# Re-laying 20 loads of the matrix A so that each partition gets 8 KB in one piece

### What is the reference?

```python
A1 = alpha * A; A1[i, i] += 1 - alpha
x = layernorm(x + relu((A1 / A1.sum(axis=1)) @ x @ W.T + b))                            # L0
x = layernorm(x + x @ W_self + (A @ x / max(A.sum(axis=1), 1)) @ W_neigh)               # L1
for _ in range(3): v = mlp(A @ u, uv weights); u = mlp(A @ v, vu weights)
x = layernorm(x + v)                                                                    # L2, u starts as x
x = layernorm(x + (A / A.sum(1)) @ x @ W_in + (A.T / A.sum(0)) @ x @ W_out)             # L3
```

### Which lines change?

The host makes one more array, `a_rows`, with the 20 half rows in the order of `SUMS`, [20, 128, 2048], so that each sum load is 1 MB in one piece in HBM, and each partition's 8 KB too. What lands in SBUF is the same, number for number. Nothing else differs: the order, the buffers, the waits and the ACT sum stay.

```diff
-def adj_resnorm(nc, x, xt, at_blocks, a_blocks, small_first, small_later, out):
+def adj_resnorm(nc, x, xt, at_blocks, a_blocks, a_rows, small_first, small_later, out):
...
                 if v >= NV:
-                    row, j = SUMS[v - NV]
-                    rows = a_blocks[HALF:, row][:, :, j * CH:(j + 1) * CH].rearrange("g p f -> p g f")
-                    sp.dma_start(land[:, RAW[v], :].rearrange("p (g f) -> p g f", f=CH), rows).then_inc(raw_in[RAW[v]], 16)
+                    sp.dma_start(land[:, RAW[v], :], a_rows[v - NV]).then_inc(raw_in[RAW[v]], 16)
                     continue
...
+    wide = adj.reshape(NCH, GJ, P, 2, GW)
+    rows_d = give("a_rows", np.stack([wide[row, j, :, 1] for row, j in SUMS]))
...
-    adj_resnorm(nc, x_d, xt_d, at_d, a_d, first_d, later_d, out)
+    adj_resnorm(nc, x_d, xt_d, at_d, a_d, rows_d, first_d, later_d, out)
```

### What did one profiled run look like?

How to read it: one execution, slowest core, us unless ns; L and a number is a source line. 1 busy time by engine, 2 the same in 40 slices (tenths; PEclk the granted TensorE clock), 3 DMA queues, 4 the chain that set the end, 5 groups by cost and what they waited for, 6 DMA issues and landing times.

```text
span 1780.7 us, 19648 instructions
## 1 busy us (share of the span) xinstructions
PE 1739.1 (98%) x7824; PEld 1416.0 (80%) x7824; DVE 1219.6 (68%) x1263; ACT 1003.6 (56%) x1240; POOL 0.2 (0%) x4
## 2 busy tenths in 40 slices
PE   9989898999999999999999999999999999999998
PEld 4477777888878888888888887888888888888886
DVE  6978777985584545654575456555488667899995
ACT  1356665855565545654475445554465546667774
POOL 0000000000000000000000000000000000000000
PEclk9999999999999999999999999999999999999999
DMA  9988889735573646665665457465566657999994
GB/s 376 347 263 292 300 281 311 282 123 208 206 290 122 233 166 237 236 223 181 222 248 213 168 225 258 153 233 216 211 220 241 231 211 300 370 363 351 382 386 159
DMA packets 75210, 446.79 MB, mean 251 GB/s; under 512 B 7152, under 2 KB 11376, under 8 KB 24304
## 3 DMA queue, kind: packets, MB, share of 16 engines
q1 hardware_dynamic: 70896, 443.45, 68.0%
q10 hardware_dynamic: 4224, 2.10, 0.4%
HBM read 443.42 MB, written 2.10 MB: 250 GB/s over the span
## 4 chain that ended last, share of the span: by engine, by line
PE 69%; DVE 1%; ACT 1%; DMA 0%; issue 0%; ACTq 0%
PE ps_main L1071 14%; PE ps_main L1073 14%; PE ps_main L1072 14%; PE ps_part L1073 6%; PE ps_part L1072 6%; PE ps_part L1071 6%; PE ps_rows L1087 3%; PE ps_h L1081 1%; PE ps_h L1082 1%; PE ps_h L1083 1%; DVE pool L1061 1%; ACT pool L736 0%; PE ps_h L1071 0%; PE ps_h L1073 0%; PE ps_h L1072 0%; PE ps_h L1119 0%
## 5 line engine op out<-in xcount | busy, mean ns | idle before, releaser
L1061 DVE TENSOR_TENSOR pool<-land,pool 128x2048 fp32r<-128x2048 f32 x377 | 859.7, 2289 | 369.6 <-ACT pool L736 329.1
L736 ACT CAST pool<-land 128x2048 fp32r<-128x2048 f32 x313 | 598.9, 1914 | 383.2 <-PE ps_part L1073 200.9
L1071 PE MATMUL ps_main<-pool,x_hi 128*128 128x512 f32 x1476 | 585.7, 397 | 26.0 <-DVE pool L1061 21.6
L1072 PE MATMUL ps_main<-pool,x_hi 128*128 128x512 f32 x1476 | 576.7, 391 | 0.0
L1073 PE MATMUL ps_main<-pool,x_lo 128*128 128x512 f32 x1476 | 576.6, 391 | 0.0
L1071 PEld LDWEIGHTS ps_main<-pool,x_hi 128*128 128x128 f32 x1476 | 278.8, 189 | 87.7 <-issue 21.6
L1073 PEld LDWEIGHTS ps_main<-pool,x_lo 128*128 128x128 f32 x1476 | 278.3, 189 | 58.5
L1072 PEld LDWEIGHTS ps_main<-pool,x_hi 128*128 128x128 f32 x1476 | 278.9, 189 | 57.0 <-issue 1.4
L1071 PE MATMUL ps_part<-pool,x_hi 128*128 128x512 f32 x712 | 279.9, 393 | 0.0
L1073 PE MATMUL ps_part<-pool,x_lo 128*128 128x512 f32 x712 | 277.2, 389 | 0.0
L1072 PE MATMUL ps_part<-pool,x_hi 128*128 128x512 f32 x712 | 277.1, 389 | 0.0
(11 more groups left out here) (115 smaller groups left out, 901.4 us busy)
## 6 DMA issues: line engine op xcount, KB each, us to landing
land<-in_at SPq DMA_DIRECT2D x333, 1024.0 KB, 4.9
land<-in_a SPq DMA_DIRECT2D x84, 1024.0 KB, 6.1
x_res<-in_x SPq DMA_DIRECT2D x8, 256.0 KB, 11.4
out<-h ACTq DMA_DIRECT2D x8, 256.0 KB, 5.4
land<-in_at SPq DMA_DIRECT2D x4, 256.0 KB, 5.4
agg<-in_xt SPq DMA_DIRECT2D x4, 256.0 KB, 17.5
h<-in_xt SPq DMA_DIRECT2D x4, 256.0 KB, 15.2
later_t<-in_later SPq DMA_DIRECT2D x1, 771.0 KB, 7.0
```

The lines of the kernel that those rows point to most:

```text
L736: nc.scalar.copy(pool[:, HI[v], :], loaded(v)).then_inc(act_groups, 1)
L1061: nc.vector.tensor_tensor(pool[:, RAW[v], :], loaded(v), pool[:, HI[v], :].bitcast(F32), ALU.subtract).then_inc(lo_done, 1)
L1071: nc.tensor.matmul(bank[:, :], tile(hi, jt), block_hi, start=t.first and j == 0, stop=False)
L1072: nc.tensor.matmul(bank[:, :], tile(hi, jt), block_lo, start=False, stop=False)
```

### What were the times without the change?

| what | value |
|---|---|
| time, median of 3 runs | 1787.71 us (1785.62 to 1789.43) |
| the profiled execution's own time | 1782.51 us |
| its span, first to last instruction | 1780.7 us |
| PE busy | 1739.1 us (98%) |
| DVE, ACT busy | 1219.6 us (68%), 1003.6 us (56%) |
| mean granted TensorE clock | 0.994 |
| DMA | 446.79 MB, mean 251 GB/s |

### What happened to the run time?

Faster: a run takes 1.3% less time than it did.

The changed kernel takes 1763.47 us (median of 4 runs, 1760.8 to 1765.63) against 1787.06 us before (1785.62 to 1789.43): a ratio of 0.9866, 95% interval 0.9846 to 0.9886, 23.6 us won. The forecast was 1764.7 us, 23.0 us won.

The account below looks back on a forecast made before the run. PE running dry behind late sum loads, 128 to 312 us, was taken as the bound. Stalls 16.4 us plus clock 6.6 us made 23.0 us: 1787.7 to 1764.7 us, range 1757 to 1778.

Parts of the forecast that it names:

- The price: Sum load, issue to ACT's start: falls from 7.85 to a cell's 4.88 us alone, from 5.84 to 2.47 queued.
- At 134.70: PE stall of 5.88 us behind late sum loads: goes whole, 5.9 us won.
- At 187.25: PE stall of 6.09 us at row 5's first sum: PE starts 4.5 us earlier, 1.6 us stay.
- At 277.86: PE stall of 5.30 us near row 7's first sum: 2.6 us go, 2.7 stay.
- at 243.20: PE stall of 1.78 us, DVE waiting for ACT's square root: taken as gone, 1.8 us.
- the small ones: Five short PE stalls at the ends of rows 3 and 5, 4.85 us together: 3.2 us stay.
- The clock: Three half-clock pieces of PE work, 13.5 us, after the long stalls: all 6.6 us lost there won back.
- B: Rival: DVE becomes the bound or the clock still falls; 8 to 18 us won, about 1776 us; chance 0.20.
- A: The forecast itself: 18 to 28 us won, 1760 to 1770 us; chance 0.60.
- C: Rival: every stall goes through a reserve growing row to row; 30.5 us won, 1757 us; chance 0.10.
- D: Rival: the pieces were not the reason, a sum load stays at 7.85 us; no change, 1787.7 us; chance 0.06.
- E: Rival: the new array shifts other inputs in HBM, cells land more slowly, last stage suffers; slower; chance 0.04.

Follow-up runs that it names:

- rows34_only: Kernel before, with the new layout for only the 8 sum loads of rows 3 and 4, the other 12 old: 1775.51 us, ratio 0.9938.
- near_2kb: Changed kernel, but each partition's 8 KB of a sum load in four 2 KB pieces 4 KB apart in HBM: 1767.57 us, ratio 0.9909.
- plain_rows: Changed kernel, but sum loads read straight from A, 8 KB in one piece, 16 KB from partition to partition: 1765.66 us, ratio 0.9888.
- same_again: The changed kernel timed once more, nothing edited: 1764.66 us against 1785.29 for the kernel before, ratio 0.9880.
- padded_2kb: Kernel before, with the four 2 KB pieces 8 MB and 16 KB apart instead of 8 MB: 1786.16 us, ratio 1.0002.
- first_sum_later: Changed kernel with only the first sum load of each row issued later, behind the second cell, plan made anew: 1757.81 us, ratio 0.9841.

### Why the prediction came out as it did, step by step

**The cause of the stalls: right.** A late sum load, the loads behind it, ACT and DVE waiting in order, PE dry: in rows34_only the stall near 129 us went with the loads of rows 3 and 4, and those at 180 and 273 us stayed with the loads of rows 5 to 7.

**The price: the number right, the reason mostly wrong.** 4.82 us was measured for the forecast 4.88, 2.46 for 2.47. The prediction put the price down to the small pieces; the runs show that the stride through memory, 2 KB out of every 8 KB, made up more than two thirds of the 3 us, and the size of the pieces 0.44 us at most (near_2kb against plain_rows). The number came out because the change takes away both at once, and that is luck as far as the reason goes. By the Trainium skill's rule ("DMA: Bandwidth & Descriptors", Specifications: line rate from 512 B on) pieces of 2 KB and of 8 KB would cost the same, and these 0.44 us come near to that. The prediction held 7.85 against 4.88 us against it, but those two loads differ in their stride as well as in their pieces. The same page of the Trainium skill, section "Latency and other measured facts", tells of copies that slow down when the rows in HBM lie at a large power of two (512 KB and more) and of a padding of the pitch that restores the rate; here it was a pitch of 8 KB, and 2 KB more per partition restored 2.2 us, while 16 KB more between the cells restored nothing.

**The idle time: 16.4 us forecast, 14.6 measured** (23.9 - 9.3). At 134.70 all went, as forecast. At 187.25, 1.6 us were to stay and 2.75 did: the cell issued at 166.65 started ACT at 172.64, 5.99 us later and not 4.88, since the sum load just ahead of it started ACT 170.16 - 163.91 = 6.25 us after its issue; I had taken the bare price there, though the queue was not empty. At 277.86, 2.26 stayed of the forecast 2.7, at 243.20 0.25 for 0, and of the small ones 4.04 for 3.2.

**The clock: 6.6 us forecast, about 2 measured in this profile.** The step that failed is "I take the whole 6.6 us as won". PE works 5.83 + 3.40 = 9.2 us at half the clock; by the same working as in the prediction (about 0.49 of it lost) that is 4.5 us, so 2.1 are won. The prediction took the pauses that would stay as too short for a fall, from one pause of 1.78 us without a fall and one of 5.30 with one. The pauses that stayed were long enough here: the clock fell after 1.90 and 1.07 us close together and after 2.75, and not after 2.26. The bounds, 0 and 6.6, held this.

**The sum.** 14.6 + 2.1 = 16.7 us, against the 17.5 between the profiled executions. Over the whole run PE's idle time fell by 14.5 us (1780.7 - 1739.1 = 41.6 before, 1763.1 - 1736.0 = 27.1 after) and its busy time by 3.1, of which the 2.1 are part. 23.0 was too much for that pair. The medians, 20.6 and 23.6 us apart in two sets, are nearer to it, and the clock is the likely place of the difference. The medians of the kernel before lie 2.8 and 4.6 us above its profiled execution; the mean granted clock is 0.994 in that execution and 0.989 to 0.992 in the 13 runs beside same_again. padded_2kb, as slow as the kernel before, left a profile (1787.82 us) of this kind:

```profile
128.00:312.00 184.00, 160.52 (x678) 130.99 (x677) 135.72 (x164) 118.67 (x237) 0.00 (x0) 0.91 0.87 291
```

PE is idle as long as in the earlier trace rows, but the granted clock is 0.91 instead of 0.95, and over the whole run PE is busy 5.2 us longer (1744.3 against 1739.1). If all of the 2.8 and 4.6 us is clock, the change won some 5 to 7 us by the clock against the medians (2.1 + 2.8 or 4.6; an estimate, which no second profile of the kernel before shows). That this is near the forecast 6.6 would be luck: the kernel before mostly loses more than its profile showed, and the changed one still loses some.

**The rivals.** B was partly right: the clock still fell, and the 17.5 us of the pair lie in its range, while the medians lie in A's. DVE did not become the bound; in first_sum_later PE runs nearly without a pause with the same work on DVE. C did not come about: 9.3 us of stalls stayed, and they went when one load per row was moved, not by a reserve. D had the reason mostly right, the pieces were not it, but its outcome did not follow, since the new layout changes the stride too. E did not come about: the late stretch is unchanged (200.00 us of PE busy, 368 GB/s).

### What carries over to other kernels?

When a load is slow for its bytes, time it alone (issue to its reader's start) against another of the same size, and then vary one thing at a time: piece, distance, pitch; here reading a quarter of each 8 KB row was dearer than the small pieces, and the plain matrix would have done as well as a second layout. A late load costs what stands behind it in each fixed order: follow it through queue, ACT and DVE to PE, and price each stall by its own chain rather than by shares of busy time. After a stall is shortened, see what stands next in that chain: the few us that were left here went by moving one load per row.

### What did the runs show of the hardware that was not expected?

A load of 1 MB that takes 2 KB out of every 8 KB was slow (7.85 us), out of every 10 KB not (5.67), with pieces of the same size equally far apart otherwise. The granted clock fell to 0.50 after quite short pauses of PE, and not each time: the single pause of 1.78 us in the kernel before did not bring a fall; in rows34_only one of 1.92 us did; in the kernel after one of 2.75 us did and one of 2.26 didn't. Near 12 us, one and the same kernel did both: in same_again a pause of 2.25 us was followed by 3.4 us at 0.50, in the kernel after one of 2.85 us was not. So the loss behind a pause of 2 to 3 us can't be read from its length alone.
